# Writing out the attention batch loops and dividing the first head group's copies by kind

### What does this kernel compute?

```python
# L0: (B, N, D) = (8, 1024, 256) in this case
y = jnp.einsum('nm,bmd->bnd', adj, x)
out = jnp.einsum('bnd,do->bno', y, weight) + bias
# L1: H = 8 heads, HD = 32
q = (x @ Wq + bq).reshape(b, n, H, HD)
k = (x @ Wk + bk).reshape(b, n, H, HD)
v = (x @ Wv + bv).reshape(b, n, H, HD)
scores = jnp.einsum('bqhd,bkhd->bhqk', q, k) / jnp.sqrt(jnp.float32(HD))
scores = scores + (1.0 - adj)[None, None, :, :] * -1000000000.0
attn = jax.nn.softmax(scores, axis=-1)
out = jnp.einsum('bhqk,bkhd->bqhd', attn, v).reshape(b, n, d)
return out @ Wo + bo
# whole
x = _layernorm(x + _L0(x), axis=-1)
x = _layernorm(x + _L1(x), axis=-1)
```

### What does the change do?

On each of the five engines the hardware loop over the attention batches becomes a Python loop, so that each batch has instructions of its own with constants in its waits in place of a register's value. For the first head group GpSimd now issues the copies of the keys of all four heads (before: heads 1 to 3) and SyncE those of the queries alone (before: also head 0's keys). SyncE's wait for the fourth low half, which stood ahead of head 0's keys, falls away for group 0. The first part's loops and the order of the engines' work within a batch stay.

```diff
--- before.py
+++ after.py
@@ -607,7 +607,7 @@
         late_low = {0: (QF - 3,), 1: (QF - 2, QF - 1)}
 
 
-        pool_copies = [(1, 1), (2, 1), (3, 1)]
+        pool_copies = [(hh, 1) for hh in range(HG)]
 
         def wait_placed(engine, head, batches):
 
@@ -640,11 +640,11 @@
 
                 for hh in range(HG):
                     for which in range(2):
+                        if g == 0 and (hh, which) in pool_copies:
+                            continue
                         if hh == 0:
-
                             sp.wait_ge(qk_lo_ready, at(b, QF, 4 * g + 3 + which))
-                        if g or (hh, which) not in pool_copies:
-                            place_head(sp, g, hh, which)
+                        place_head(sp, g, hh, which)
 
             def load_x1(b):
 
@@ -674,7 +674,7 @@
             place(0, 0)
             place(0, 1)
             load_x1(1)
-            with sp.Fori(0, B - 2) as b:
+            for b in range(B - 2):
                 batch(b, False)
             batch(B - 2, True)
             sp.wait_ge(normed, B)
@@ -730,7 +730,7 @@
                 ins.then_inc(normed, 1)
 
             place(0)
-            with pool.Fori(0, B - 1) as b:
+            for b in range(B - 1):
                 batch(b, False)
             batch(B - 1, True)
 
@@ -818,7 +818,7 @@
                         x1_high(b + 1, i - STEPS)
 
             front(0)
-            with act.Fori(0, B - 1) as b:
+            for b in range(B - 1):
                 attention(b, False)
                 front(b + 1, b)
             attention(B - 1, True)
@@ -957,7 +957,7 @@
             for f in range(VF):
                 values(0, f)
             qk_low(0, 4)
-            with dve.Fori(0, B - 1) as b:
+            for b in range(B - 1):
                 attention(b, False)
             attention(B - 1, True)
             dve.wait_ge(shift_ready, B)
@@ -1133,7 +1133,7 @@
             for f in (0, 1):
                 project_qk(0, f)
             rest_of_front(0)
-            with pe.Fori(0, B - 1) as b:
+            for b in range(B - 1):
                 attention(b, False)
             attention(B - 1, True)
 
```

### What did one profiled run look like?

One profiled execution on the slowest core, in us unless ns is written; L12 is line 12 of the kernel. 1 busy time (PEld: TensorE's weight loads), 2 busy tenths in 40 slices (PEclk: granted clock), 3 DMA queues, 4 the chain that ended last, 5 costly groups with the idle time before them and its releaser, 6 DMA issues.

```text
span 1537.5 us, 43307 instructions
## 1 busy us (share of the span) xinstructions
PE 1465.2 (95%) x15936; PEld 1227.1 (80%) x15936; DVE 1160.6 (75%) x2420; ACT 1096.5 (71%) x2008; POOL 295.9 (19%) x429
## 2 busy tenths in 40 slices
PE   7999997999989999999899989999999999999996
PEld 6888886788878887888788868887788778887885
DVE  5544345788778887888688868886888688878886
ACT  4221211798779876998599859985998599868985
POOL 5232430121122112211220122102211211022111
PEclk9999999999999999999999999999999999999998
DMA  6112223700081007200630054004500360026000
GB/s 209 56 55 75 89 82 94 180 2 3 2 206 44 2 2 180 71 2 3 161 90 2 2 136 114 2 3 113 137 2 2 77 173 2 3 50 172 2 2 29
DMA packets 64710, 101.08 MB, mean 66 GB/s; under 512 B 7536, under 2 KB 50160, under 8 KB 64496
## 3 DMA queue, kind: packets, MB, share of 16 engines
q1 hardware_dynamic: 61040, 88.76, 21.4%
q0 software_dynamic: 3456, 9.44, 2.6%
HBM read 31.07 MB, written 16.78 MB: 31 GB/s over the span
## 4 chain that ended last, share of the span: by engine, by line
PE 72%; issue 5%; DVE 2%; ACT 2%; SPq 1%; DMA 1%; DVEq 0%; ACTq 0%; POOL 0%
PE psum L1065 26%; PE psum L1040 18%; PE psum L1086 17%; PE psum L1009 4%; PE psum L1000 4%; SPq L623 1%; PE psum L977 1%; DVE psum L874 1%; PE psum L1072 1%; DMA q_parts<-probsT 1%; DVE probsT L887 1%; ACT probs L796 1%; DMA k_parts<-probsT 0%; ACT probsT L789 0%; DVE far L874 0%
## 5 line engine op out<-in xcount | busy, mean ns | idle before, releaser
L874 DVE CUSTOM_DVE_ANT_0 psum<-psum,mask 128x1024 f32<-128x1024 f32 x512 | 628.6, 1228 | 153.6 <-PE psum L1040 103.7
L796 ACT ACTIVATE probs<-psum,far 128x1024 f32<-128x1024 f32 x512 | 573.1, 1119 | 74.2 <-DVE far L874 64.7
L1065 PE MATMUL psum<-ident,probs 128*128 128x128 f32 x4096 | 535.4, 273 | 0.5
L1065 PEld LDWEIGHTS psum<-ident,probs 128*128 128x128 f32 x4096 | 474.1, 141 | 70.4 <-ACT probsT L782 11.6
L1040 PE MATMUL psum<-k_parts,q_parts 96*128 96x512 f32 x1024 | 369.2, 442 | 35.4 <-issue 16.3
L782 ACT ACTIVATE probsT<-psum 128x512 f32<-128x512 f32 x512 | 304.4, 595 | 24.7 <-PE psum L1065 22.9
L1086 PE MATMUL psum<-probsT,v 128*32 128x128 f32 x8192 | 276.7, 276 | 2.4 <-ACT probsT L789 2.4
L887 DVE COPY probsT<-psum 128x512 f32<-128x512 f32 x384 | 260.2, 678 | 0.0
L1086 PEld LDWEIGHTS psum<-probsT,v 128*32 128x32 f32 x8192 | 208.0, 109 | 45.4 <-issue 39.8
L1040 PEld LDWEIGHTS psum<-k_parts,q_parts 96*128 96x128 f32 x1024 | 155.4, 191 | 100.3 <-issue 72.0
L703 POOL TENSOR_TENSOR recip_wide<-recip,ones 128x128 f32<-128x128 f32 x128 | 51.1, 399 | 693.0 <-DVE recip L892 693.0
(11 more groups left out here) (90 smaller groups left out, 1607.8 us busy)
## 6 DMA issues: line engine op xcount, KB each, us to landing
q_parts<-probsT SPq DMA_DIRECT2D x96, 128.0 KB, 3.1
q_parts<-q_staged SPq DMA_DIRECT2D x96, 128.0 KB, 2.8
k_parts<-x SPq DMA_DIRECT2D x96, 128.0 KB, 2.6
k_parts<-probsT POOLq DMA_DIRECT2D x72, 128.0 KB, 5.1
xin<-in_x SPq DMA_DIRECT2D x8, 1024.0 KB, 6.6
x_rows<-h SPq DMA_DIRECT2D x8, 1024.0 KB, 8.7
x<-x_rows SPq DMA_DIRECT2D x8, 1024.0 KB, 8.1
h<-x_rows SPq DMA_DIRECT2D x8, 1024.0 KB, 5.7
```

The source lines that it names most:

```text
L796: act.activation(probs[:, i % 2], slot(i), ACT.Exp, bias=far[:, i:i + 1], scale=-1.0, accum_out=sums[:, i // HG, i % HG:i % HG + 1]).then_ ...
L874: dve.tensor_tensor_reduce(slot(i), slot(i), mask[:, i // HG % NT, :], 1.0, FAR, ALU.add, ALU.min, far[:, i:i + 1]).then_inc(masked, 1)
L1065: ins = pe.transpose(psum[:, ring_bank(kind, i), t * P:(t + 1) * P], probs[:, i % 2, kt * P:(kt + 1) * P], ident[:])
```

### What were the times without the change?

| | before |
|---|---|
| time, median of 3 runs | 1539.06 us (1538.66 to 1542.21) |
| profiled execution: time / span | 1539.64 us / 1537.5 us |
| TensorE matmul (PE) busy | 1465.2 us, 95% |
| VectorE (DVE) / ScalarE (ACT) / GpSimd (POOL) busy | 1160.6 / 1096.5 / 295.9 us |
| chain that ended last | PE 72%, issue 5%, DVE 2%, ACT 2%, SyncE's queue (SPq) 1%, DMA 1% |
| q_parts<-probsT, issued by SyncE | x96, 128 KB each, 3.1 us from issue to landing |
| k_parts<-probsT, issued by GpSimd | x72, 128 KB each, 5.1 us from issue to landing |

### Faster or slower?

New time over old: 0.9974, so close to no change.

The changed kernel takes 1535.25 us in the median of 20 runs (1529.96 to 1537.89), the kernel before 1538.35 us (20 runs, 1536.52 to 1542.38). The ratio is 0.9974, 95% interval 0.9966 to 0.9983: faster by 0.3%, where 1518 us was predicted.

What follows compares the result with a forecast made beforehand. TensorE was taken to bound the attention part, stopping only between batches; savings of 16.2 us at six inner boundaries, 2.2 at the last and 2.5 at the first sum to 21 us, thus 1518 us, range 1504 to 1531.

Steps and rivals of the forecast that it cites:

- about 3 us for the loops: At six inner batch boundaries, loops written out alone would give some 0.5 us each, since the 24 copies bind behind them.
- the rest for the division: At batch boundaries, new split and straight loops together save 2.7 us at six inner, 2.2 at last, 2.5 at first.
- The step that failed: At inner boundaries, the seventh score product comes at 21.5 us behind SyncE's first query copy, against 24.2 with back-edges.
- the second score product starts near 10 us: At a boundary, head 1's queries are issued about 2 us earlier, so the second product starts near 10 us.
- The fourth product was put at 16.5 us: At a boundary, the fourth product starts where the last of 24 copies landed before, near 16.5 us.
- The gain of straight code: Read at the last boundary, without back-edge: seventh product at 23.7 us against 24.2, some 0.5 us at each of six boundaries.
- the sum: Over the batch boundaries: 16.2 + 2.2 + 2.5 = 21 us saved, thus 1518 us.
- The strongest case against: At eight boundaries, crowded GpSimd key copies land head 0's keys at 12 us, not 8.5; 1 us later each, 1547 us; slower 0.05.

### Why was the prediction wrong?

The change made the kernel 0.26% faster (1535.25 us against 1538.35), where 1518 us was forecast, in a range of 1504 to 1531. The direction held and the size did not.

**The main cause.** The two parts of the change work against each other. The loops written out, with the copies divided as before, take 1527.55 us, ratio 0.9920 (0.9906 to 0.9934). Adding the new division to them gives the changed kernel, ratio 0.9974: some 8 us are lost again. With the loops kept, the new division alone is slower than the kernel before, 1557.41 us, ratio 1.0114. The forecast had it the other way round: about 3 us for the loops (0.5 us at six boundaries) and the rest for the division. The step that failed is the one that let the division bring the seventh score product of each batch from 24.2 to 21.5 us behind the first query copy: it came at 24.04, and with the loops alone at 23.16. The division does let the second product start earlier, but the third then waits until 15.4 us, and TensorE runs at half clock behind that wait.

**The division does not end the wait, it moves it one product on.** The reasoning was that SyncE, issuing queries alone, brings head 1's queries earlier, so that the second score product starts near 10 us behind the first query copy. That step held: 10.6 us in the mean, 13.7 before. But all 24 copies share the same transfer engines, and while GpSimd's are in flight its queue moves most of the bytes: between 7 and 11 us, at one boundary, 0.73 MB against SyncE's 0.15 in the changed kernel, 0.75 against 0.32 with the old division. SyncE's ninth copy, head 2's last query piece, releases the third product at 15.4 us with twelve copies on GpSimd. With nine the ninth copy released its product at 13.0 to 13.5 us, in three kernels with different orders. One of them is the changed kernel with nothing but head 3's three key copies moved from GpSimd to the end of SyncE's queue (13.5 us). The Trainium skill, page DMA: Bandwidth & Descriptors, section "Issuing engines are not separate DMA queues", says that what scalar, sync and gpsimd start runs on the same 16 engines and interleaves; the trace agrees, though the shares are far from even here. That the bytes bind and not the issuing was shown by halving them: with the same 24 copies of 64 KB in place of 128 the third product started at 11.9 to 12.2 us, nothing waited for a copy, and the kernel took 1502.67 us.

**The terms that were mis-sized.** The fourth product was put at 16.5 us, where the last copy had landed in the kernel before; it started at 17.8. The last query copy landed at 17.4 us in the mean in the changed kernel (15.9 with the loops alone), and when TensorE's wait was filled with ten useless products, the fourth still came at 17.5, so 1.0 us of the 1.3 is the copies' landing. From the fourth to the seventh 5 us were assumed, and no row had shown so little: the kernel before took 5.8 in the mean. In straight code at full clock it took 5.2 to 5.6, and the changed kernel took 6.2. The seventh was put at 21.5 us and came at 24.04. Eight boundaries of 2.5 us are 20 us, less the 0.34 us that each of the seven stretches between them gained: within 1 us that is the distance of 17 us between the forecast and the result.

**The clock was left out.** Behind its wait of 2.3 to 3.4 us TensorE ran at half clock: the granted clock over a boundary's seven products was 0.79 to 0.89 of full speed, single score products took 1.20 us in place of 0.73, and eight turns 1.91 us in place of 1.04. With the wait filled the clock was 1.00, the seventh product came at 22.9 us in place of 24.0, and the kernel took 1525.59 us, ratio 0.9915 (0.9901 to 0.9930), for ten more products in each batch. The Trainium skill, page TensorE: Matmul & The Clock Gate, section "Part 1: The HAM clock gate", says that an idle array falls to half rate and sustained activity releases it; the trace agrees. With the loops alone written out the wait is nearly as long (1.7 to 3.0 us), but earlier: the clock stayed at 1.00 at four boundaries, and at the other four it was back at 0.96 or more from the fourth product on. From there to the seventh that kernel took 5.5 us in the mean and the changed kernel 6.2, while their fourth products start almost together (at 17.7 and 17.8 us). So most of what the division costs at a boundary is where the wait falls and what runs slowly behind it.

**The end of the program was left out too.** GpSimd's last instruction, a DRAIN that ends the program, took 9.85 us with the 96 copies that it issues under the new division and 7.9 with the 72 of the old one. It took the same 9.8 to 9.9 us when the copies had half of the bytes, so the count sets it and not the bytes. These 2 us are paid once and belong to the 8 us that the division lost.

**The loops were undervalued, on one sample.** The gain of straight code was read from the last boundary alone, where the seventh product came at 23.7 us. That boundary had a wait of 3.3 us. Over eight boundaries of the kernel with only the loops written out the mean was 23.2, and the best four were at 22.2 to 22.8. The stretch behind it, 134.1 us in each looped batch, fell to 133.8, which was left out of the sum. Together 8 x 1.1 + 7 x 0.35, 11 us.

**What the back-edge is.** Behind the branch TensorE was idle for 2.7 us in the kernel before, VectorE for 5.5 and ScalarE for 4.6. With the new division and the loops kept it was 3.5, 7.7 and 7.3 us; with the bytes of the copies halved in that kernel 1.0 for TensorE and 2.8 for VectorE, and the time fell to 1523.8 us (one run). So what the engines wait for there is held up by the copies. Packets of the instruction queues (six, some 0.06 MB) appear in the transfers at that point, none to two of them in straight code; that these packets are what is waited for is the likeliest reading, and it was not shown by itself.

**The strongest case against.** The forecast named, as the way to a slower time, that head 0's keys would be crowded on GpSimd's queue. They were not: the first product started at 8.2 us in the mean. Crowding it was, but of SyncE's queue by GpSimd's, two heads further on.

**What stays open.** Why 263 to 267 GB/s are moved between 7 and 11 us in some orders and 224 to 228 in others. That both queues copy the same head at once does not explain it: with always different heads it was 228. What sorts all seven kernels that were read for it is the half of the partitions that the queues read. While both read from partitions 0 to 63, or both from 64 to 127, 185 to 212 GB/s were moved; while one read from each half, 241 to 269. In the changed kernel, whose queues pass through the heads side by side, both are in one half up to 8 us and again from 10.5 us on, which fits that its last query copy lands at 17.4 us and not at 15.9. One kernel was built for this, with one queue reading only partitions 0 to 63 and the other only 64 to 127: 246 GB/s between 3 and 7 us (189 to 195 in all the others). It took 1558.72 us, since its second product needed SyncE's twelfth copy. So the halves are well supported as the cause of the rate, and no kernel shows yet that time can be won with them. The Trainium skill, page SBUF — State Buffer, section "The DMA port swizzle", puts the two halves on eight ports each; the trace agrees, by the rates just given (185 to 212 GB/s against 241 to 269). The Trainium skill, same page, section "Can I just issue two DMAs to hit both halves?", has only 6%, over a single transfer; here two queues in different halves moved 28% more than two in the same half (246 against 193), and the measurement decides.

### What carries over to other kernels?

When several queues issue copies that an engine consumes in order, write down for each consumer which copy of which queue it needs last and what all queues have in flight by then: a copy that nobody needs yet on one queue delays the needed one on another, and an earlier first arrival can be paid for by a later third. Test the parts of a change one by one before adding their effects, since here one part gave 12 us and the other took 8 back (18 us when alone). Where TensorE has to wait for a few microseconds, look at its granted clock in the windows behind the wait as well as at the wait. Where two queues copy out of the same tensor, look also at which half of the partitions each of them reads at a time.

### What did the runs show of the hardware that was not expected?

- GpSimd's queue got a larger share of the transfer engines than SyncE's while both had copies waiting: 0.73 MB against 0.15 to 0.32 MB in 4 us, for copies of the same size.
- Two queues whose copies read from the same half of the partitions moved 185 to 212 GB/s together, from different halves 241 to 269.
- The DRAIN that ends GpSimd's program took 7.9 us with 72 copies issued by GpSimd and 9.8 to 9.9 with 96, whether they had 128 KB or 64: 0.08 us for each copy.
- The price of a loop's back-edge depends on the transfers under way: 1.0 us on TensorE with 64 KB copies (one run), 2.7 to 3.5 us with 128 KB ones, and on VectorE 2.8 with the former, 5.5 to 7.7 with the latter.
- Ten score products at full clock (2.46 us) ahead of a wait made the kernel about 9 us faster (ratio 0.9915 against 0.9974), by keeping the clock up.
- In straight code each batch's stretch behind the boundary took 133.7 to 134.0 us in place of 134.1, though no large wait went away there; why is open.
